# Adding the experts' weighed results to the stored rows in the DMA: a decoder layer on eight cores

## The chip, the cores and the metric

The kernel runs on the eight cores of one Trainium2 chip. Each core takes 4 of the 32 batch elements (256 tokens each, 1,024 tokens per core) and holds all the weights; the cores exchange nothing. The time is the device time of the slowest core in microseconds (us). TensorE multiplies matrices, VectorE, ScalarE and GpSimd work on tiles, SyncE issues plain DMAs, and GpSimd also issues the indirect DMAs, whose rows are found by an index.

## What is computed

A decoder layer in three parts, each followed by a residual and a layer norm. The third part is the one that the change touches:

```python
x = _layernorm(x + attn(x))                  # gated linear attention
x = _layernorm(x + xattn(x, ctx))            # cross attention, 16 heads
# mixture of experts: 8 experts, each token goes to 2
probs = softmax(xf @ gate_w + gate_b)
gates, expert_idx = top_k(probs, 2)
h = relu(einsum('nc,ech->neh', xf, w1) + b1)
expert_out = einsum('neh,ehc->nec', h, w2) + b2
weights = einsum('nk,nke->ne', gates, one_hot(expert_idx, 8))
x = _layernorm(x + einsum('ne,nec->nc', weights, expert_out))
```

## The kernel before

Linear attention runs over the four elements first, then the cross attention over the four elements, with the pairs of heads p = 0 to 7 as the inner loop; each engine has its instructions in an order written out by hand, and semaphores join them. The routing of element n - 1 is laid into the pairs of element n: `route_logits` at p = 2, `route_choice` at p = 3, `route_blocks` at p = 4, `route_slots` at p = 5, `route_weights` at p = 6, all on VectorE between copies out of PSUM (`c_PT`, `c_oT_lo`) and the maxima of the scores (`c_top`). The last element's routing runs after its cross attention, among the first expert blocks. Nearly every routing operation waits for the one before (`link`), and `r.mask` also goes to TensorE, which counts ranks from it.

A slot is a row of `dispatched_rows` in HBM: 23 blocks of 128 rows, each block for one expert, each row 256 values of a token and a word that says where its result belongs. `dispatch` (GpSimd, line 1088) scatters an element's rows to their slots in four indirect DMAs, two tiles of 128 tokens times two experts. A token's two slots are told apart by size: the higher slot goes to `slot[0]`, the lower to `slot[1]`, and `route_weights` finds the probabilities that belong to each. Rows of a block that no token fills carry an index beyond the bounds, and the scatter of the results leaves them out.

The experts' stage (`experts_pass`) works block by block. GpSimd gathers block b (`gather`, line 1888, tile `e_xb`, eight buffers), TensorE transposes it and multiplies by both weights, ScalarE and VectorE copy between, VectorE copies the result to `y_sb` (line 2191, six buffers), and GpSimd scatters it with an indirect DMA to `expert_shares` (line 2002), which has a row for each of a token's two results. On GpSimd scatter(b) and gather(b + 6) follow each other. The first gathers behind the last element's dispatch (blocks 5 to 7) stand behind scatters 0 and 1. At the end SyncE waits for all scatters and loads the shares in eight DMAs (line 1991), having loaded the residual x2 earlier (line 1984); for each group of two tiles VectorE adds both shares, each times its weight, to the residual (`add_shares`, line 2229), takes the statistics (2235, 2242 to 2246), GpSimd makes scale and shift, ScalarE applies them, and SyncE stores the group.

Of the kernel before, what the change touches and what calls it, by code (L numbers as in the profile page):

```python
# [27 lines left out]
P = 128  # L28
# [852 lines left out]
def cross_attention_pass(nc, block, sems, shared, weights, router, experts, x, context, gamma, x_out, finish_before, before):  # L881
# [81 lines left out]
    with ExitStack() as ctx:  # L963
# [38 lines left out]
        res_loaded = sem("res_loaded"); x_stored = sem("x_stored")  # L1002
# [6 lines left out]
        counted = [c_loaded, x_loaded, res_loaded, x_stored, scores, bias_made,  # L1009
# [12 lines left out]
        outr = x_out.rearrange("b (t p) d -> b p t d", p=P)  # L1022
# [3 lines left out]
        def _(sp):  # L1026
# [11 lines left out]

            def residual(n):
# [3 lines left out]
            def store(n):  # L1043
                sp.wait_ge(x2_made, n * TT + TT + 1)
                sp.dma_start(element(outr, n), x2).then_inc(x_stored, 16)
# [18 lines left out]
            sp.wait_ge(x_stored, 16 * B + 1)  # L1064

        @block.gpsimd
        def _(pool):
# [3 lines left out]
            def copy_rows(n):  # L1071
# [3 lines left out]
                nc.gpsimd.iota(rows[:, :, :, D:D + 1].bitcast(I32), pattern=[[router.TOKENS, TOP], [P, TT], [0, 1]], base=n * T,  # L1075
# [4 lines left out]
            def dispatch(n):  # L1080
# [3 lines left out]
                pool.wait_ge(router.slots_made, TOP * (n + 1))  # L1084
                for tt in range(TT):
                    for k in range(TOP):
                        t = n * TT + tt
                        nc.gpsimd.indirect_dma_start(shared.dispatched, bass.IndirectOffsetOnAxis(router.slot[k][:, t:t + 1], 0), rows[:, k, tt, :],
# [332 lines left out]
        def _(ve):  # L1421
# [59 lines left out]
            def normalise(n):  # L1481
                ve.wait_ge(rstd_made, n * 2 + 3)

                ve.wait_ge(x_stored, n * 16 + 1)

                if n > 0:
                    ve.wait_ge(router.sent, 16 * TOP * TT * n)
                    ve.wait_ge(router.rows_made, 2 * n)
# [37 lines left out]
            def route_choice(n):  # L1526
# [9 lines left out]
                link(dve.tensor_copy(r.chosen[:, :, 0:TOP], r.best[:, :, 0:TOP]))  # L1536
                ve.sem_inc(dve_gate, 1)
                for tt in range(TT):
                    ins = dve.match_replace(r.others[:, tt], r.chosen[:, tt], r.prob[:, tt], -1.0)
# [25 lines left out]
            def route_slots(n):  # L1565
# [799 lines left out]
```

## Time and profile before

| what | us |
|---|---|
| median of 3 timed runs (lowest, highest) | 496.06 (496.02, 497.17) |
| the profiled execution | 497.29 |
| its span on the slowest core (core 3) | 495.6 |
| spans of the eight cores | 486.8 to 495.6 |
| TensorE busy in the span | 413.7 (83%) |
| VectorE / ScalarE / GpSimd busy | 326.6 / 205.2 / 164.7 |

Times in the trace count from the first instruction of the core. The cross attention of elements 1, 2 and 3 lies at about 195 to 357 us, the last element's routing at 366 to 377, the expert blocks from 364 to 472, and the end behind that. The waits that matter are read where they stand, since the shares of busy time are means over stages that differ.

### The profile page before, as it was taken

The numbers are of one execution on the slowest core, as the hardware profiler recorded it, in microseconds if no ns is written. First come the engines' busy times: TensorE is split into PE (matmuls) and PEld (weight loads), VectorE is DVE, ScalarE is ACT, GpSimd is POOL, SyncE is SP. The second block draws the span as 40 slices with busy tenths as digits, with TensorE's granted clock in tenths as the row PEclk, the third lists the DMA queues.
The fourth block names the chain that finished last, engine by engine and source line by source line (L and its number), as shares of the span: only waits on it lengthen the run. The fifth ranks groups of instructions, "written<-read, shape, count | busy, mean of one in ns | idle before, by whom it ended". The sixth has DMA issues, their size and how long they took to land.

```text
span 495.6 us, 8174 instructions; the slowest of 8 cores (486.8 to 495.6 us)
## 1 busy us (share of the span) xinstructions
PE 413.7 (83%) x2678; PEld 329.0 (66%) x2678; DVE 326.6 (66%) x840; ACT 205.2 (41%) x545; POOL 164.7 (33%) x276
## 2 busy tenths in 40 slices
PE   4398989878698999999999899985768799999800
PEld 3266767646586789766987689763646688888700
DVE  0959798975576755888388937887858356433344
ACT  4323334434258932874258613876221122222003
POOL 5300202010305511446034531545724545444312
PEclk9789899998799999999999999997878999999955
DMA  6872262424120001100110010699101212311052
GB/s 184 216 130 94 73 173 58 144 75 128 33 68 2 0 2 46 44 24 32 34 44 2 1 45 2 179 300 287 55 25 44 77 58 89 122 61 44 8 169 85
DMA packets 36484, 40.35 MB, mean 81 GB/s; under 512 B 4979, under 2 KB 31860, under 8 KB 36441
## 3 DMA queue, kind: packets, MB, share of 16 engines
q1 hardware_dynamic: 33468, 32.46, 23.2%
q0 software_dynamic: 2976, 7.38, 4.6%
q8 instruction: 23, 0.38, 0.3%
q14 instruction: 17, 0.14, 0.1%
HBM read 25.60 MB, written 11.47 MB: 75 GB/s over the span
## 4 chain that ended last, share of the span: by engine, by line
PE 48%; DVE 16%; issue 4%; ACT 4%; DMA 4%; POOL 4%; another core or an unknown queue 1%; SPq 0%; POOLq 0%; DVEq 0%; ACTq 0%
PE e_yps L68 7%; PE c_ring L61 6%; PE c_ring L63 5%; PE c_ring L62 5%; PE c_score L1179 4%; PE c_ring L1214 3%; PE c_ring L1202 3%; DVE c_top L1438 2%; PE e_hps L62 2%; PE e_hps L61 2%; PE e_hps L63 2%; PE e_tps L2074 2%; ACT c_E L1365 2%; POOL e_xb L1888 1%; DMA e_share<-expert_shares 1%
## 5 line engine op out<-in xcount | busy, mean ns | idle before, releaser
L1100 POOL TENSOR_SCALAR c_E<-c_E,c_recip 128x256 f32<-128x256 f32 x128 | 59.0, 479 | 76.7 <-DVE c_recip L1444 76.7
L1365 ACT ACTIVATE c_E<-c_score,c_bias 128x256 f32<-128x256 f32 x128 | 58.9, 482 | 0.0
L68 PE MATMUL e_yps<-e_w,e_hT 128*128 x184 | 43.5, 380 | 0.0
L1202 PE MATMUL c_ring<-s_ident,c_E 128*128 128x128 f32 x256 | 36.8, 284 | 6.3 <-POOL c_E L1100 4.8
L1438 DVE TENSOR_REDUCE c_top<-c_score 128x4 f32<-128x1024 f32 x32 | 39.1, 1221 | 3.4 <-PE c_score L1179 3.1
L1202 PEld LDWEIGHTS c_ring<-s_ident,c_E 128*128 128x128 f32 x256 | 28.6, 144 | 15.9 <-POOL c_E L1100 10.8
L1214 PE MATMUL c_ring<-c_PT,c_V 128*64 128x256 f32 x256 | 35.6, 405 | 4.0 <-issue 3.6
L2002 POOL DMA_INDIRECT expert_shares<-e_y_sb,e_xb x23 | 24.5, 1067 | 40.7 <-DVE e_y_sb L2191 36.7
L68 PEld LDWEIGHTS e_yps<-e_w,e_hT 128*128 128x128 f32 x184 | 33.2, 191 | 3.9
L462 PE MATMUL g_grp<-g_level_x,g_level_k 128*128 128x256 f32 x128 | 29.8, 381 | 3.3 <-issue 2.4
L462 PEld LDWEIGHTS g_grp<-g_level_x,g_level_k 128*128 128x128 f32 x128 | 24.2, 190 | 9.4 <-issue 5.2
L1888 POOL DMA_INDIRECT e_xb<-dispatched_rows,o_block_rows x23 | 26.4, 1149 | 10.8 <-issue 6.1
L2184 DVE COPY e_hT<-e_tps 128x512 f32<-128x512 f32 x23 | 15.9, 690 | 20.1 <-PE e_tps L2074 19.8
L2141 ACT ACTIVATE e_h_f<-e_hps 128x512 f32<-128x512 f32 x23 | 13.7, 597 | 37.0 <-PE e_hps L63 34.5
L2135 ACT ACTIVATE e_xbT_hi<-e_xps 128x256 fp32r<-128x256 f32 x23 | 8.8, 384 | 47.3 <-PE e_xps L2044 39.6
L1365 ACT ACTIVATION_READ_ACCUMULATOR c_E<-c_score,c_bias 128x1 f32 x128 | 27.6, 215 | 0.0
L363 POOL TENSOR_TENSOR g_rms<-g_msq,s_neg_half 128x2 f32<-128x2 f32 x4 | 2.8, 697 | 74.4 <-DVE g_msq L748 74.4
L2191 DVE COPY e_y_sb<-e_yps 128x256 f32<-128x256 f32 x23 | 9.8, 425 | 26.1 <-PE e_yps L68 14.6
L1357 ACT ACTIVATE c_PT<-c_ring 128x512 f32<-128x512 f32 x32 | 19.2, 600 | 16.4 <-PE c_ring L1202 16.4
L1214 PEld LDWEIGHTS c_ring<-c_PT,c_V 128*64 128x64 f32 x256 | 16.4, 140 | 13.9 <-issue 6.1
L1433 DVE COPY c_PT<-c_ring 128x512 f32<-128x512 f32 x32 | 21.9, 684 | 4.0 <-PE c_ring L1202 3.3
L61 PE MATMUL c_ring<-c_cT_hi,c_wkv_hi 128*128 128x256 f32 x64 | 20.2, 315 | 4.8 <-DVE c_cT_lo L1430 4.6
(265 smaller groups left out, 1165.4 us busy)
## 6 DMA issues: line engine op xcount, KB each, us to landing
e_w_raw<-in_L_ffn_w_dram SPq DMA_DIRECT2D x8, 512.0 KB, 10.6
e_w<-in_L_ffn_w_dram SPq DMA_DIRECT2D x8, 512.0 KB
dispatched_rows<-s_unfilled SPq DMA_DIRECT2D x1, 3036.0 KB, 15.6
c_wkv_raw<-in_L_xattn_w_kv_dram SPq DMA_DIRECT2D x4, 512.0 KB, 6.8
e_share<-expert_shares SPq DMA_DIRECT2D x8, 256.0 KB, 4.6
g_level_x<-g_level_q SPq DMA_DIRECT2D x16, 96.0 KB, 2.3
g_x_in<-in_x_dram SPq DMA_DIRECT2D x4, 256.0 KB, 8.7
g_base_x<-g_base_f SPq DMA_DIRECT2D x16, 64.0 KB, 2.0
```

Source lines behind the costliest of these rows:

```text
L61: nc.tensor.matmul(out, w_at(w.hi), m_at(m.hi), start=first, stop=False, skip_group_check=True)
L62: nc.tensor.matmul(out, w_at(w.hi), m_at(m.lo), start=False, stop=False, skip_group_check=True)
L63: return nc.tensor.matmul(out, w_at(w.lo), m_at(m.hi), start=False, stop=last, skip_group_check=True)
L68: return nc.tensor.matmul(out, w, m, start=first, stop=last, skip_group_check=True)
L462: mm = nc.tensor.matmul(to[:, 256 * m:256 * m + 256], level_k[:, lev, c * T + b * P:c * T + b * P + P], level_x[:, lev, c, :, b * 64:b * 6 ...
L1100: ins = nc.gpsimd.tensor_scalar(e, e, recip[:, p % 4, j, tt:tt + 1], 1.0, ALU.mult, ALU.mult)
L1202: mm = nc.tensor.transpose(to[:, m * P:m * P + P], E[:, p % 4, j, tt, st * P:st * P + P], ident[:])
L1214: mm = nc.tensor.matmul(to[heads, 0:T], V[:, st, p, j, :], PT[:, p % 2, 2 * j + st, :], start=st == 0, stop=st == TT - 1, tile_position=(0 ...
L1365: ins = nc.scalar.activation(E[:, p % 4, j, tt, :], score[:, 2 * (p % 2) + j, tt, :], ACT.Exp, bias=bias[:, p % 4, j, tt:tt + 1], scale=SCALE,
L1438: dve.tensor_reduce(top[:, p % 4], score[:, 2 * (p % 2):2 * (p % 2) + 2], AX.X, ALU.max).then_inc(top_made, 1)
L1888: self.nc.gpsimd.indirect_dma_start(self.xb[:, position % self.XB, :], None, self.shared.dispatched, bass.IndirectOffsetOnAxis(self.router ...
L2002: nc.gpsimd.indirect_dma_start(shares, bass.IndirectOffsetOnAxis(xb[:, b % XB, D:D + 1].bitcast(I32), 0), y_sb[:, b % YB, :], None, bounds ...
```

## The change

The results are weighed when they are copied out of PSUM, and the scatter adds them, in the DMA, to a tensor `sums` in which x2 has been stored. `sums` has one row per token and 128 spare rows, to which the padding rows of a block go. Each scatter waits until the one before has landed, so that two adds to one row cannot cross; the first also waits for the stores of x2 of elements 0 to 2, and the one at block 5 for the last store. For the weight to travel with the row, a token's two slots are told apart by the rank of probability: `route_ranked`, behind `route_choice`, writes the two probabilities into the rows and makes a mask for each rank; `route_weights` goes. The end loads one row per token, without the adds.

```diff
@@ dispatch (GpSimd)
-                pool.wait_ge(router.slots_made, TOP * (n + 1))
+                pool.wait_ge(router.slots_made, n + 1)
+                pool.wait_ge(router.weights_made, n + 1)
@@ routing (VectorE)
-                dve.tensor_scalar(r.mask[:, 0:TT], r.others[:, :, 0:NE], 0.0, None, ALU.is_lt).then_inc(r.mask_made, 1)
+                dve.tensor_scalar(r.mask[:, 0:TT], r.others[:, 1, :, 0:NE], 0.0, None, ALU.is_lt).then_inc(r.mask_made, 1)
+
+            def route_ranked(n):
+
+                dve.tensor_scalar(rows[:, :, :, D + 1].rearrange("p k t -> p t k"), r.best[:, :, 0:TOP], 1.0, None, ALU.mult).then_inc(r.weights_made, 1)
+                link(dve.tensor_copy(r.chosen[:, 0, :, 0:1], r.best[:, :, 0:1]))
+                ve.sem_inc(dve_gate, 1)
+                for tt in range(TT):
+                    ins = dve.match_replace(r.others[:, 0, tt], r.chosen[:, 0, tt], r.prob[:, tt], -1.0)
+                link(ins)
+                link(dve.tensor_scalar(r.ranked[:, 0], r.others[:, 0, :, 0:NE], 0.0, None, ALU.is_lt))
+                ve.wait_ge(r.mask_made, n + 1)
+                link(dve.tensor_tensor(r.ranked[:, 1], r.mask[:, 0:TT], r.ranked[:, 0], ALU.subtract))
...
-                link(dve.scalar_tensor_tensor(out=r.place[:], in0=r.place1[:], scalar=1.0, in1=r.mask[:, 0:TT], op0=ALU.add, op1=ALU.mult))
-                link(dve.tensor_reduce(r.high[:], r.place[:], AX.X, ALU.max))
+                for k in range(TOP):
+                    ins = dve.scalar_tensor_tensor(out=r.place[:, k], in0=r.place1[:], scalar=1.0, in1=r.ranked[:, k], op0=ALU.add, op1=ALU.mult)
+                link(ins)
                 link(dve.tensor_reduce(r.both[:], r.place[:], AX.X, ALU.add))
-                at = slice(n * TT, (n + 1) * TT)
-                dve.tensor_scalar(r.slot[0][:, at], r.high[:], -1.0, None, ALU.add).then_inc(r.slots_made, 1)
-                dve.scalar_tensor_tensor(out=r.slot[1][:, at], in0=r.both[:], scalar=-1.0, in1=r.high[:], op0=ALU.add,
-                                         op1=ALU.subtract).then_inc(r.slots_made, 1)
-
-            def route_weights(n):
...
+                dve.tensor_scalar(r.slot[:, :, n * TT:(n + 1) * TT], r.both[:], -1.0, None, ALU.add).then_inc(r.slots_made, 1)
@@ the scatter (GpSimd)
-                nc.gpsimd.indirect_dma_start(shares, bass.IndirectOffsetOnAxis(xb[:, b % XB, D:D + 1].bitcast(I32), 0), y_sb[:, b % YB, :],
-                                             None, bounds_check=PLACES - 1, oob_is_err=False).then_inc(y_stored[b % YB], 16)
+
+                if b == 0:
+                    pool.wait_ge(router.x_stored, 16 * (BATCH - 1))
+                else:
+                    pool.wait_ge(y_stored[(b - 1) % YB], 16 * ((b - 1) // YB + 1))
+                if b == EARLY:
+                    pool.wait_ge(router.x_stored, 16 * BATCH)
+                nc.gpsimd.indirect_dma_start(sums, bass.IndirectOffsetOnAxis(xb[:, b % XB, D:D + 1].bitcast(I32), 0), y_sb[:, b % YB, :],
+                                             None, bounds_check=TOKENS + P - 1, oob_is_err=True, compute_op=ALU.add).then_inc(y_stored[b % YB], 16)
@@ the result's copy (VectorE)
-                dve.tensor_copy(y_sb[:, b % YB], yps[:, b % 2, 0:D]).then_inc(y_made, 1)
+                dve.tensor_scalar(y_sb[:, b % YB], yps[:, b % 2, 0:D], xb[:, b % XB, D + 1:D + 2], None, ALU.mult).then_inc(y_made, 1)
@@ the end (SyncE, VectorE)
-                for k in range(TOP):
-                    src = shares[k * TOKENS + g * GT * P:k * TOKENS + (g + 1) * GT * P, :]
-                    sp.dma_start(share[:, k * TT + g * GT:k * TT + (g + 1) * GT], src.rearrange("(t p) d -> p t d", p=P)).then_inc(share_loaded[g], 16)
+                src = sums[g * GT * P:(g + 1) * GT * P, :]
+                sp.dma_start(joined[:, group(g)], src.rearrange("(t p) d -> p t d", p=P)).then_inc(joined_loaded[g], 16)
...
-            ve.wait_ge(res_loaded, 32)
-            add_shares(0)
             for g in range(GROUPS):
                 statistics(g)
-                if g + 1 < GROUPS:
-                    add_shares(g + 1)
                 variances(g)
```

On VectorE, in the cross attention of each of elements 1 to 3, this stands behind the probabilities (`r_mask` says which experts were chosen, `c_recip` is the reciprocal that GpSimd waits for, `c_PT` the copy that TensorE waits for). Before:

```order
L1536 COPY r_chosen<-r_best 128x2x2
L1539 MATCH_REPLACE r_others<-r_chosen,r_prob 128x16 x2
L1542 TENSOR_SCALAR r_mask<-r_others 128x16
L1444 RECIPROCAL c_recip<-c_total 128x4
L1433 COPY c_PT<-c_ring 128x4x128
```

And now:

```order
L1534 COPY r_chosen<-r_best 128x2x2
L1537 MATCH_REPLACE r_others<-r_chosen,r_prob 128x16 x2
L1540 TENSOR_SCALAR r_mask<-r_others 128x16
L1544 TENSOR_SCALAR r_rows<-r_best 128x2x2
L1545 COPY r_chosen<-r_best 128x2
L1548 MATCH_REPLACE r_others<-r_chosen,r_prob 128x16 x2
L1550 TENSOR_SCALAR r_ranked<-r_others 128x16
L1552 TENSOR_TENSOR r_ranked<-r_mask,r_ranked 128x16
L1443 RECIPROCAL c_recip<-c_total 128x4
L1432 COPY c_PT<-c_ring 128x4x128
```

The six instructions of the ranking stand between the mask and the reciprocal; in the last element they stand between the mask and the rest of block 2's rows in the same way.

On GpSimd, behind the last element's dispatch, the scatters of blocks 0 to 3 and the gathers among them, with the semaphores that each waits for (`e_y_made` is the result's copy, `e_y_stored` the landing of a scatter). Before:

```order
L2002 DMA expert_shares<-e_y_sb,e_xb 2048x256 [waits e_y_made] x2
L1888 DMA e_xb<-dispatched_rows,o_block_rows 128x264 [waits r_ordered,r_sent]
L1888 DMA e_xb<-dispatched_rows,o_block_rows 128x264 [waits r_ordered] x2
L2002 DMA expert_shares<-e_y_sb,e_xb 2048x256 [waits e_y_made]
L1888 DMA e_xb<-dispatched_rows,o_block_rows 128x264 [waits r_ordered,e_y_stored0,e_x_ps]
```

And now:

```order
L1994 DMA sums<-e_y_sb,e_xb 1152x256 [waits r_x_stored,e_y_made]
L1994 DMA sums<-e_y_sb,e_xb 1152x256 [waits e_y_stored0,e_y_made]
L1884 DMA e_xb<-dispatched_rows,o_block_rows 128x264 [waits r_ordered,r_sent]
L1884 DMA e_xb<-dispatched_rows,o_block_rows 128x264 [waits r_ordered] x2
L1994 DMA sums<-e_y_sb,e_xb 1152x256 [waits e_y_stored1,e_y_made]
L1884 DMA e_xb<-dispatched_rows,o_block_rows 128x264 [waits r_ordered,e_y_stored0,e_x_ps]
```

Nothing has changed places here, but each scatter now waits for the landing of the one before.

## Rows read from the trace of the kernel before

**Rows 1.** Cores: span and mean granted clock of TensorE.
```profile
core 3: 495.6 us, clock 0.928
```

**Rows 2.** Chain that ended last, from 470 us on: start, duration, what.
```profile
470.61 2.12 DMA expert_shares<-e_y_sb,e_xb
...
472.88 0.36 SPq L1991
...
474.31 6.06 DMA e_share<-expert_shares
```

**Rows 3.** Timeline of the end: start, duration, engine, line, operation, out<-in [idle before].
```profile
476.99 1.67 DVE L2229 SCALAR_TENSOR_TENSOR e_acc<-e_share,r_weight,e_acc 128x256 f32<-128x256 f32 x4 [7.15 <-DMA e_share<-expert_shares]
...
487.72 0.74 DVE L2235 BATCH_NORM_STATS2 e_stats<-e_acc 128x6 f32<-128x256 f32 x2
...
488.97 0.16 DVE L2246 TENSOR_SCALAR e_var<-e_mv 128x2 f32<-128x2 f32 x1
```

**Rows 4.** Timeline of VectorE in the cross attention of element 1.
```profile
218.42 0.17 DVE L1536 COPY r_chosen<-r_best 128x4 f32<-128x4 f32 x1
...
219.16 0.17 DVE L1542 TENSOR_SCALAR r_mask<-r_others 128x16 bf16<-128x16 f32 x1
219.24 0.17 DVE L1444 RECIPROCAL c_recip<-c_total 128x4 f32<-128x4 f32 x1
...
228.53 0.42 DVE L1576 SCALAR_TENSOR_TENSOR r_place<-r_first,r_mask 128x16 f32<-128x16 f32 x1
...
229.62 0.68 DVE L1433 COPY c_PT<-c_ring 128x512 f32<-128x512 f32 x1
...
231.15 0.16 DVE L1586 TENSOR_TENSOR r_is_high<-r_place,r_high 128x16 f32<-128x16 f32 x1
...
231.98 0.19 DVE L1590 TENSOR_REDUCE r_weight<-r_part 128x4 f32<-128x32 f32 x1
```

**Rows 5.** Timeline of TensorE in the same stretch.
```profile
230.36 0.65 PE L1202 MATMUL c_ring<-s_ident,c_E 128*128 128x128 f32 x4 [0.52 <-DVE c_PT L1433]
```

**Rows 6.** Chain that ended last, element 3: the dispatch and the gather behind it.
```profile
343.01 4.87 DMA dispatched_rows<-r_rows,r_slot
...
348.69 0.34 POOL e_xb L1888
```

**Rows 7.** Timeline of all engines, last element's routing and the first blocks.
```profile
371.98 0.42 DVE L2177 TENSOR_TENSOR e_xbT_lo<-e_xps,e_xbT_hi 128x256 fp32r<-128x256 f32 x1
...
372.39 0.17 DVE L1550 TENSOR_TENSOR r_rank<-e_route,r_count 128x16 f32<-128x16 f32 x1
...
383.19 0.97 POOL L2002 DMA_INDIRECT expert_shares<-e_y_sb,e_xb  x1 [0.27 <-issue]
...
385.70 0.97 POOL L2002 DMA_INDIRECT expert_shares<-e_y_sb,e_xb  x1 [1.54 <-issue]
...
389.85 0.44 PE L2044 MATMUL e_xps<-s_ident,e_xb 128*128 128x128 f32 x2 [1.65 <-DMA e_xb<-dispatched_rows,o_block_rows]
```

**Rows 8.** Timeline of GpSimd: scatters 4, 10 and 19 to 21.
```profile
401.20 1.71 POOL L2002 DMA_INDIRECT expert_shares<-e_y_sb,e_xb  x1 [3.85 <-DVE e_y_sb L2191]
...
425.77 1.02 POOL L2002 DMA_INDIRECT expert_shares<-e_y_sb,e_xb  x1 [1.78 <-DVE e_y_sb L2191]
...
462.62 0.97 POOL L2002 DMA_INDIRECT expert_shares<-e_y_sb,e_xb  x1 [3.08 <-DVE e_y_sb L2191]
466.50 0.97 POOL L2002 DMA_INDIRECT expert_shares<-e_y_sb,e_xb  x1 [2.91 <-DVE e_y_sb L2191]
468.77 0.97 POOL L2002 DMA_INDIRECT expert_shares<-e_y_sb,e_xb  x1 [1.30 <-DVE e_y_sb L2191]
```

**Rows 9.** Stretches: length, busy us of PE, PEld, DVE, ACT, POOL; PEclk, DMA share, GB/s.
```profile
427.00:427.75 0.75, 0.75 (x5) 0.67 (x4) 0.49 (x1) 0.00 (x0) 0.68 (x1) 1.00 0.26 80
...
470.61:472.73 2.12, 0.00 (x0) 0.00 (x0) 0.00 (x0) 0.00 (x0) 0.97 (x1) 0.92 0.01 0
```

**Rows 10.** The gathers of line 1888: from issue to landing.
```profile
DMA to landing us min/median/max: 2.8/2.8/3.9
```

More of the change, by code:

```diff
@@ L878, in rest_piece, with cross_attention_pass @@
         self.nc.vector.tensor_tensor(at(split.lo), at(split.raw), at(split.hi).bitcast(F32), ALU.subtract).then_inc(self.w_lo, 1)
-def cross_attention_pass(nc, block, sems, shared, weights, router, experts, x, context, gamma, x_out, finish_before, before):
+def cross_attention_pass(nc, block, sems, shared, weights, router, experts, x, context, gamma, finish_before, before):
     B, T, D = x.shape
@@ L1037, in inputs, with store @@
                 sp.dma_start(x_in[:], element(xr, n)).then_inc(x_loaded, 16)
+            def store(n):
+                sp.wait_ge(x2_made, n * TT + TT + 1)
+                sp.dma_start(shared.sums[n * T:(n + 1) * T, :].rearrange("(t p) d -> p t d", p=P), x2).then_inc(x_stored, 16)
             def residual(n):
@@ L1074, in copy_rows @@
                 pool.wait_ge(router.sent, 16 * TOP * TT * n)
-                nc.gpsimd.iota(rows[:, :, :, D:D + 1].bitcast(I32), pattern=[[router.TOKENS, TOP], [P, TT], [0, 1]], base=n * T,
+                nc.gpsimd.iota(rows[:, :, :, D:D + 1].bitcast(I32), pattern=[[0, TOP], [P, TT], [0, 1]], base=n * T,
                                channel_multiplier=1).then_inc(router.rows_made, 1)
@@ L1676, in step @@
                             route_slots(n - 1)
-                        elif p == 6 and not last:
-                            route_weights(n - 1)
-                        elif p == 6:
+                        elif last and p == 6:
                             order_early(n - 1)
@@ L1692, in step @@
                             experts.rest_piece(ve, e)
-                    if last and unit == "h":
-                        route_weights(n - 1)
                     if unit in ("q2", "q3"):
@@ L1753, in __init__ @@
         self.reached = sb("reached", [P, TT, NE, MOST]); self.jumps = self.reached
-        self.first = sb("first", [P, TT, NE]); self.place1 = self.first; self.place = sb("place", [P, TT, NE])
-        self.high = sb("high", [P, TT]); self.both = sb("both", [P, TT])
-        self.slot = [sb(f"slot{k}", [P, B * TT], I32) for k in range(self.TOP)]
-        self.is_high = sb("is_high", [P, TT, NE]); self.is_low = sb("is_low", [P, TT, NE]); self.part = sb("part", [P, self.TOP, TT, NE])
-        self.weight = sb("weight", [P, self.TOP, B * TT])
+        self.first = sb("first", [P, TT, NE]); self.place1 = self.first; self.place = sb("place", [P, self.TOP, TT, NE])
+        self.both = sb("both", [P, self.TOP, TT])
+        self.slot = sb("slot", [P, self.TOP, B * TT], I32)
+        self.ranked = sb("ranked", [P, self.TOP, TT, NE])
         self.EARLY = max(0, -(-(self.TOP * T * (B - 1) - NE * (P - 1)) // P))
@@ L1903, in rest_piece, with experts_pass @@
         self.nc.vector.tensor_tensor(self.W1.lo[:, e], self.W1.raw[:, e], self.W1.hi[:, e].bitcast(F32), ALU.subtract).then_inc(self.w1_lo, 1)
-def experts_pass(nc, block, sems, shared, weights, router, last_element, x, out, w_shape):
-    BATCH, T, D = x.shape
+def experts_pass(nc, block, sems, shared, weights, router, last_element, shape, out, w_shape):
+    BATCH, T, D = shape
     TOKENS = BATCH * T
@@ L1927, in experts_pass @@
     EARLY = router.EARLY
-    shares = nc.dram_tensor("expert_shares", (PLACES, D), F32, kind="Internal").ap()
+    sums = shared.sums
     with ExitStack() as ctx:
@@ L2167, in _ @@
                 for t in range(TT)[group(g)]:
-                    nc.scalar.activation(at(t), at(t), ACT.Identity, bias=shift[:, t:t + 1],
+                    nc.scalar.activation(joined[:, t], joined[:, t], ACT.Identity, bias=shift[:, t:t + 1],
                                          scale=rstd[:, t:t + 1]).then_inc(res_made, 1)
@@ L2219, in _ @@
             run(1, BLOCKS, {1: [last_element["order_rest"], lambda: mark(1), lambda: total(1)], EARLY: [lambda: mark(2)], EARLY + 1: [lambda: total(2)],
[L2220 to L2230 removed]
+                            EARLY + 3: [lambda: mark(3)], EARLY + 4: [lambda: total(3)]})
             def statistics(g):
[L2233 removed]
+                ve.wait_ge(joined_loaded[g], 16)
                 for t in range(TT)[group(g)]:
[L2235 removed]
+                    ins = dve.bn_stats(stats[:, t], joined[:, t])
                 ins.then_inc(tail_chain, 1)
```

75 lines of the change are left out of this document (24 added, 51 removed).

## Prediction

> **What bounds the kernel now.** I read the spans of the cores first [rows 1]: core 3 ends last, and the rows are its trace. Then the chain that ended last, backwards from the end. From the landing of the last scatter (470.61 + 2.12 = 472.73) to the end at 495.6 TensorE has nothing to do: SyncE issues the loads of the shares, they land, VectorE adds and normalises, and the stores follow [rows 2, 3]. Before that, in the blocks of the experts, TensorE sets the pace: GpSimd's scatters stand 4.1 us apart ((425.77 - 401.20) / 6) and wait for VectorE's copy of a result that TensorE made [rows 8]. Between two blocks GpSimd has idle time, so a scatter's own duration lies on no path there. Ahead of the experts, in elements 1 to 3 of the cross attention, the chain runs on VectorE from softmax maxima through the routing to the copy of the last transposed probabilities: the timeline has no idle time on VectorE there, and TensorE waits 0.52 us for that copy [rows 4, 5]. So three things matter: VectorE's routing, the scatters' landings where one now waits for the other, and the end.
>
> **The sum's base.** The profiled execution took 497.29 us, 495.6 of them the span; the median of the three timed runs is 496.06, 1.2 less. I work out a difference and add it to either.
>
> **The end (a gain).** Eight loads of shares become four loads of sums, and sixteen weighted adds go. Before: the first issue is at 472.88, the first weighted add at 476.99, 4.1 us later, and the statistics of the last group begin at 487.72, 15.0 us behind the last landing [rows 2, 3]. After: the first group is one load in place of a pair, so its issue ends 0.4 us sooner and its bytes take half as long: in place of 476.99 - 472.73 = 4.3 us the statistics can begin about 3.5 us behind the last landing. Then VectorE does four groups, one behind the other. A group's statistics to its variance took 487.72 to 489.05 where the next could start (the variance's row at 488.97 and 0.08 to the next issue), 1.33 us [rows 3]; the loads land faster than that (2 MB took until 480.37, so 1 MB is about half as long), so VectorE is the bound and the last group begins at 3.5 + 3 x 1.33 = 7.5 us. What follows (scale, shift, activation, store, 7.9 us to the end) is unchanged. Gain 15.0 - 7.5 = 7.5 us. If group 0 landed as late as the pair did, the gain is 6.7; if a group took 1.0 us in place of 1.33, 8.5.
>
> **Routing on VectorE (a loss).** Ranking adds a scalar multiply of two probabilities, a copy, two MATCH_REPLACE with their loads, a compare and a subtract, right behind the mask and ahead of the reciprocal that frees GpSimd. Copy to mask took 219.16 - 218.42 = 0.74 us [rows 4]; the multiply costs an issue slot (219.24 - 219.16 = 0.08), the compare and subtract about 0.2 each (from 231.15 to 231.98 four such steps took 0.83). Sum 1.22 us. In the slots, the place to copy stretch (228.53 to 229.62, 1.09 us) loses one reduction and one small operation and gains one product: about 0.2 less. So +1.02 us per element. The five operations of the weights that go were 1.0 us too, but they stand behind the copy that TensorE waits for (231.15 against 229.62), and TensorE waits for nothing there; they give nothing back [rows 4, 5]. Elements 1 and 2: 2 x 1.02 = 2.05 us. Element 3: the path continues over the dispatch, which lands 4.87 us after its last start, among the weight loads [rows 6]; if the loads set that landing nothing is lost, if not 1.02 is. I take 0.6. Last element, ahead of the blocks: mask, then the rest of the rows at 371.98, then the rank at 372.39, with no gap [rows 7]: +1.22 for the ranking, -0.19 for the slots, 1.03 us, and the dispatch and with it everything in the experts is later by that. Routing 3.7 us.
>
> **The adding scatter.** Each scatter now waits on GpSimd until the one before has landed; behind the waiting instruction stand the gathers, and behind these TensorE's transposes. Let L be the time from a scatter's start to its landing. How soon a queued indirect DMA starts behind a landing: 348.69 - 347.88 = 0.8 us [rows 6]. So scatters cannot stand closer than L + 0.8. The trace has no adding DMA. Its floor: the last scatter, which moved no bytes at all, needs 2.12 us [rows 2, 9]; the bytes of the scatter at 425.77 lie in the 0.75 us from 427.00 to 427.75, which ends 2.0 us after its start, so a plain one lands by about 2.3 [rows 8, 9]. Its ceiling: a gather, which reads as many rows from HBM, lands after 2.8 [rows 10]; read and then write without any overlap is 2.8 + 2.3 = 5.1. Nearest is a gather (the stored row must be read too) with some of the write stretch left over: 2.8 + 0.3 = 3.1, which I take. The padding rows, dropped before, are now written to spare rows, so the last blocks' scatters are full too.
> - Start: scatter 1 started 2.51 us after scatter 0 (383.19, 385.70) and becomes 3.9: +1.39 us. Gather 5 stands behind it, and TensorE had already waited 1.65 us for it, so all is passed on [rows 7].
> - Blocks: 3.9 is under 4.1, so nothing is lost. Gathers run six blocks ahead, which hides a late one; if that cover were gone, every 0.1 us over 4.1 costs 0.1 us per block.
> - Last blocks: plain starts were 462.62, 466.50, 468.77 and 470.61 [rows 2, 8]. Now 466.52, 470.42, 474.32, and the landing is at 477.42 in place of 472.73: +4.7 us.
>
> The multiply of the result while it is copied, in place of a plain copy of the same size, I cost at 0 within 0.1: between two blocks GpSimd idles 1.78 us waiting for it, so without cover it would show only in the last blocks [rows 8]. The residual loads that go lay beside other work; so does the store of x2, which only has a new target.
>
> **Sum.** Routing 3.7, start 1.4, last blocks 4.7, end -7.5: **+2.3 us**, that is 499.6 for the profiled execution and 498.4 for the median. As a function of L (up to 3.1): 3.7 + (L - 1.7) + (3 L - 4.6) - 7.5.
>
> **The rivals.**
> - *The scatters become the bound* (slower by far). From L = 3.3 on, L + 0.8 passes the 4.1 us of a block, and the 18 gaps from scatter 4 (401.20) to scatter 22 are all that long. With L = 3.7: 401.20 + 18 x 4.5 + 3.7 = 485.9, 13.2 later than 472.73; with the start (2.0), routing and end, +11.3 us, 507.4. At the ceiling of 5.1 it is +39. For it: a read and a write in one, and GpSimd's own row of a scatter is now and then longer (1.71 us at 401.20 against 1.02 at 425.77 [rows 8]), which L would carry. Against: the byte stretch is only 0.75 us of 2.3. The Trainium skill, "DMA: Bandwidth & Descriptors", section "Two DMAs through the same engine are not ordered", tells of read-modify-write packets whose next read started before the earlier write had ended, which speaks against the ceiling; no run here shows it yet.
> - *Only the read is added* (no change). L is a gather's 2.8: 3.7 + 1.1 + 3.8 - 7.5 = +1.1 us, 497.1. For it: an empty scatter takes 2.12 and one with bytes hardly more, so bytes cost little. Beside that stands the same page's section "Anatomy of one DMA — SWDGE (gpsimd) path": about 2.0 us fixed plus bytes at 436 GB/s; an estimate from it for twice 128 KB is 2.6 us, by which the sum would be +0.3; the fixed part agrees with the 2.12 here.
> - *The add is free* (faster). The adding scatter lands as quickly as a plain one, L = 2.3: 3.7 + 0.6 + 2.3 - 7.5 = -0.9, and the loss in element 3 hides behind the weight loads: -1.5; if elements 1 and 2 hide theirs too, -3.6: 492.5 to 494.6. It decides from L below 2.3. For it: the full and the empty scatter differ so little. Against: the gather's 0.5 us more for reading, and no idle time on VectorE in elements 1 and 2.
>
> **How the numbers follow.** Forecast (L 2.9 to 3.3, 497.5 to 499.4) 0.33; scatters bound 0.25; only the read 0.24; free 0.18. Differences under 0.3% (1.5 us) count as none, about what a measurement of this kernel can tell. Slower 0.33 + 0.25 = 0.58, same 0.24, faster 0.18. Range 494 to 508: it leaves out half of "free" below and L above 3.7 above, about 0.2 together.
>
> **What would show it.** In the profile of the changed kernel: starts of the scatters in the middle 4.1 us apart (else the scatters bind); the last three about 3.9 apart; gather 5 some 2.4 us further behind the last element's mask than before; the reciprocal behind the ranking 1.2 us later; from the last landing to the end about 15.4 us in place of 22.8. The prediction fails first if L is not near 3.1: each 0.1 us is 0.4 us below 3.3, and 2 us above.

## The result and the profile after

The changed kernel takes 515.6 us (median of ten runs) beside 496.8 of the kernel before on the same chip: **1.038 times as long, 95% interval 1.036 to 1.041**. The prediction was 498.4 us with a range of 494 to 508. The direction came out, the size did not. In some executions some cores of a die show a lower clock (0.88 in place of 0.92) and take longer; those are left out of all ratios, and where a run, or the kernel before beside it, had hardly any others (half rows, and the first runs of gathers ahead, two late and half residual), only rows of undisturbed cores, or of scatters, are read.

The slowest core of the profiled execution (515.75 us) is another one now [rows 1], and the slack between cores is smaller: 508.5 to 513.7 us, where it was 486.8 to 495.6.

```profile
core 4: 513.7 us, clock 0.926
```

Where the time went is read best by landmarks that both traces have, in the median of the eight cores (starts of VectorE's mask and of GpSimd's scatters; the forecast column is the prediction's own terms, put into these stretches):

| stretch | before | after | change | forecast |
|---|---|---|---|---|
| start to the first mask | 217.3 | 217.9 | +0.6 | 0 |
| elements 1 and 2, mask to mask | 108.6 | 112.0 | +3.4 | +2.05 |
| element 3, to the last mask | 42.4 | 43.5 | +1.1 | +0.6 |
| last mask to scatter 0 | 11.3 | 12.2 | +0.9 | +1.03 |
| scatter 0 to scatter 4 | 15.9 | 21.5 | +5.6 | +1.4 |
| scatter 4 to scatter 22 | 69.4 | 85.9 | +16.5 | +3.7 |
| scatter 22 to the end | 24.4 | 18.9 | -5.5 | -6.5 |

The changes add up to 22.6, more than the 18.8 of the times, because a time is that of the slowest core and the one of before stood 5.8 us over the median of its cores (495.6 against 489.8), the one of now about 2.5. All stretches but the last cost more than forecast or about that, and the two of the scatters make up 22.1 of the 28.1 us lost.

**The scatters.** GpSimd's scatters in the changed kernel, grouped by line: duration of one (least, median, most, in ns), what ended the idle time before them, and issue to landing:

```profile
L1994 POOL DMA_INDIRECT sums<-e_y_sb,e_xb x23: 1548/1586/2272, 386.1 to 494.4; - x23
...
  DMA sums<-e_y_sb,e_xb: 27.6, 13
  DVE e_y_sb L2183: 15.8, 6
...
DMA to landing us min/median/max: 3.6/3.8/5.2
```

Line 1994 is now waiting for its own kind (27.6 us, 13 times) where line 2002 waited for VectorE's copy [rows 8]. GpSimd's own part went from 1.02 to 1.59 us, and L, from start to landing, is 3.8 us where the prediction took 3.1. The chain that ended last shows what follows from it:

```profile
428.56 3.68 DMA sums<-e_y_sb,e_xb
...
432.36 0.53 issue
...
433.10 3.92 DMA sums<-e_y_sb,e_xb
```

A landing at 432.24, 0.86 us until GpSimd has started the next scatter, the next landing: 4.5 to 4.8 us a block in place of 4.1. From scatter 4 to scatter 22 every gap, on all eight cores, is the landing of the scatter before plus 0.82 to 0.86 us. The landings are not all alike: 20 of these 144 took 4.3 to 5.4 us, so their mean is 3.9. Eight of the 20 are scatter 4, with GpSimd's part at 2.27 us; during each of the other twelve a 16 KB load of instructions was under way, as it was during many that were not long, so why these are long is not shown.

**The start.** Behind the dispatch scatter 1 waits for scatter 0, and gather 5 stands behind it. TensorE's timeline there, and its stretches (length, busy us of PE, PEld, DVE, ACT, POOL, then TensorE's clock as a share of 2.4 GHz, DMA share, GB/s):

```profile
395.59 0.69 PE L2036 MATMUL e_xps<-s_ident,e_xb 128*128 128x128 f32 x2 [4.65 <-DMA e_xb<-dispatched_rows,o_block_rows]
...
397.14 3.29 PE L68 MATMUL e_yps<-e_w,e_hT 128*128 x8
...
404.46 1.89 PE L68 MATMUL e_yps<-e_w,e_hT 128*128 x8
```

```profile
390.00:395.00 5.00, 0.94 (x5) 0.48 (x3) 0.48 (x1) 0.00 (x0) 3.69 (x3) 0.81 0.32 53
395.00:400.00 5.00, 4.41 (x14) 3.81 (x15) 1.12 (x2) 0.39 (x1) 3.65 (x3) 0.50 0.43 85
400.00:405.00 5.00, 5.00 (x27) 4.15 (x28) 1.78 (x4) 1.86 (x4) 2.63 (x2) 1.00 0.32 52
```

The wait is 4.65 us in place of 1.65 [rows 7], and behind it the granted clock is 0.50, 1.2 in place of 2.4 GHz: the same eight products take 3.29 us there and 1.89 a little later. So this wait costs its own length and then again what the slow clock adds: scatters 3 and 4 start 0.81 us behind their results, which come that late.

**The ranking.** VectorE in element 1, now with the six instructions between the mask and the reciprocal (before, 0.08 us lay between them [rows 4]), and TensorE's next wait:

```profile
218.36 0.17 DVE L1540 TENSOR_SCALAR r_mask<-r_others 128x16 bf16<-128x16 f32 x1
218.44 0.17 DVE L1544 TENSOR_SCALAR r_rows<-r_best 128x4 f32<-128x4 f32 x1
...
219.44 0.18 DVE L1552 TENSOR_TENSOR r_ranked<-r_mask,r_ranked 128x16 f32<-128x16 bf16 x1
219.65 0.18 DVE L1443 RECIPROCAL c_recip<-c_total 128x4 f32<-128x4 f32 x1
219.75 0.66 DVE L1432 COPY c_PT<-c_ring 128x512 f32<-128x512 f32 x1
```

```profile
221.93 1.73 PE L1201 MATMUL c_ring<-s_ident,c_E 128*128 128x128 f32 x8 [2.28 <-POOL c_E L1099]
```

The ranking is 1.21 us, as forecast. But TensorE's wait for GpSimd's probabilities goes with it, and the clock falls, to 0.50 at 223 to 225 us and to 0.87 in the mean of this stretch:

```profile
215.00:225.00 10.00, 7.65 (x59) 5.84 (x56) 8.96 (x35) 7.03 (x27) 4.52 (x10) 0.87 0.10 29
```

In the kernel before, the clock stays at 1.00 there and the row of the wait reads

```profile
221.50 1.26 PE L1202 MATMUL c_ring<-s_ident,c_E 128*128 128x128 f32 x8 [1.05 <-POOL c_E L1100]
```

so the wait grew by 1.23 us and the eight transposes behind it by 0.47. The element with this fall took 56.5 us from mask to mask, the one without it 55.5 (218.4, 274.9 and 330.4 on core 4), against 54.3 before. The length of the wait alone does not make the fall: in the next element TensorE waits longer in the same place, on all eight cores, and the transposes run at full speed:

```profile
278.49 1.26 PE L1201 MATMUL c_ring<-s_ident,c_E 128*128 128x128 f32 x8 [2.54 <-POOL c_E L1099]
```

**The end.** Loads, the first and the last statistics, the last scaling:

```profile
498.28 1.92 SPq L1976 DMA_DIRECT2D e_joined<-sums  x4
501.48 0.75 DVE L2219 BATCH_NORM_STATS2 e_stats<-e_joined 128x6 f32<-128x256 f32 x2 [16.82 <-DMA e_joined<-sums]
...
505.85 0.75 DVE L2219 BATCH_NORM_STATS2 e_stats<-e_joined 128x6 f32<-128x256 f32 x2
...
508.34 1.09 ACT L2160 ACTIVATE e_joined<-e_joined,e_shift,e_rstd 128x256 f32<-128x256 f32 x2 [0.23 <-POOL e_shift L2026]
```

The last scatter, issued at 494.45, lands at 498.13. From there the first statistics begin 3.35 us later (forecast 3.5), the last group's 7.7 (forecast 7.5; 15.0 before [rows 3]), and the end comes after 15.6 (forecast 15.4, 22.8 before).

### The profile page after: what moved, and what is told of

Same layout as the page of the kernel before. It is cut to its first block, busy times and chain, and to the rows that moved or that the text cites. A ratio compares the mean times of both kernels' runs of the same rounds, so it can differ in the third digit from the quotient of the medians.

```text
span 513.7 us, 8182 instructions; the slowest of 8 cores (508.5 to 513.7 us)
## 1 busy us (share of the span) xinstructions
PE 418.6 (81%) x2670; PEld 331.4 (65%) x2678; DVE 321.7 (63%) x832; ACT 205.9 (40%) x545; POOL 178.3 (35%) x276
## 4 chain that ended last, share of the span: by engine, by line
PE 43%; DVE 13%; DMA 12%; issue 5%; ACT 5%; POOL 3%; POOLq 0%; SPq 0%; DVEq 0%; ACTq 0%
DMA sums<-e_y_sb,e_xb 9%; PE c_ring L61 7%; PE c_ring L62 6%; PE c_ring L63 6%; PE c_score L1178 4%; PE c_ring L1213 4%; PE e_yps L68 4%; PE c_ring L1201 3%; DMA e_xb<-dispatched_rows,o_block_rows 2%; ACT c_E L1364 1%; POOL c_E L1099 1%; DVE c_top L1437 1%; PE c_ring L68 1%; PE g_grp L462 1%; DMA e_joined<-sums 1%
## 5 line engine op out<-in xcount | busy, mean ns | idle before, releaser
L1994 POOL DMA_INDIRECT sums<-e_y_sb,e_xb x23 | 37.0, 1609 | 48.9 <-DMA sums<-e_y_sb,e_xb 27.6
L68 PE MATMUL e_yps<-e_w,e_hT 128*128 x184 | 44.9, 388 | 0.0
L68 PEld LDWEIGHTS e_yps<-e_w,e_hT 128*128 128x128 f32 x184 | 34.3, 197 | 4.4
L1884 POOL DMA_INDIRECT e_xb<-dispatched_rows,o_block_rows x23 | 27.7, 1202 | 9.0 <-issue 6.7
L462 PEld LDWEIGHTS g_grp<-g_level_x,g_level_k 128*128 128x128 f32 x128 | 23.9, 190 | 10.3 <-issue 6.0
L2176 DVE COPY e_hT<-e_tps 128x512 f32<-128x512 f32 x23 | 15.9, 690 | 20.1 <-PE e_tps L2066 20.0
L2183 DVE TENSOR_SCALAR e_y_sb<-e_yps,e_xb 128x256 f32<-128x256 f32 x23 | 11.1, 483 | 26.5 <-PE e_yps L68 26.5
L1213 PEld LDWEIGHTS c_ring<-c_PT,c_V 128*64 128x64 f32 x256 | 16.5, 141 | 13.7 <-issue 6.1
## 6 DMA issues: line engine op xcount, KB each, us to landing
dispatched_rows<-s_unfilled SPq DMA_DIRECT2D x1, 3036.0 KB, 15.6
```

Of the source, the lines that this page charges most:

```text
L68: return nc.tensor.matmul(out, w, m, start=first, stop=last, skip_group_check=True)
L462: mm = nc.tensor.matmul(to[:, 256 * m:256 * m + 256], level_k[:, lev, c * T + b * P:c * T + b * P + P], level_x[:, lev, c, :, b * 64:b * 6 ...
L1213: mm = nc.tensor.matmul(to[heads, 0:T], V[:, st, p, j, :], PT[:, p % 2, 2 * j + st, :], start=st == 0, stop=st == TT - 1, tile_position=(0 ...
L1884: self.nc.gpsimd.indirect_dma_start(self.xb[:, position % self.XB, :], None, self.shared.dispatched, bass.IndirectOffsetOnAxis(self.router ...
L1994: nc.gpsimd.indirect_dma_start(sums, bass.IndirectOffsetOnAxis(xb[:, b % XB, D:D + 1].bitcast(I32), 0), y_sb[:, b % YB, :], None, bounds_c ...
```

## The experiments

The theory after the result: the time is lost because an adding scatter is long, and because each waits for the one before; either without the other costs little. Rivals: the length comes from the wait, the target or the padding rows; the adding traffic holds the blocks up whether anyone waits or not; the loss runs through the gathers that stand behind a waiting scatter. "On 496.8" below is the ratio to the kernel before, times its median.

**Without the adding, with the waits** (e1_plain).

```diff
-  None, bounds_check=TOKENS + P - 1, oob_is_err=True, compute_op=ALU.add)
+  None, bounds_check=TOKENS + P - 1, oob_is_err=True)
```

> The scatter stores its rows in place of adding them (the adding is left out, so of a row's x2 and two results only the last one stored remains); the waits of each scatter for the one before, the target and the padding rows stay. If it is the adding that makes a scatter long (3.8 us from start to landing, GpSimd's own part 1.59 us, one packet of 1 KB per row), it falls back to about 2.3 us and 1.0 us with packets of 4 KB; then 2.3 + 0.8 = 3.1 is under the 4.1 us of a block, the scatters in the middle stand 4.1 us apart, and the time is 497 to 500 us. If the length comes from the new target, the written padding rows or the wait itself, GpSimd's part stays 1.59, the landing 3.6 to 3.8 and the spacing 4.6: 513 to 516 us.

Measured: ratio 1.003 (0.9998 to 1.0064), 498.3 on 496.8. GpSimd's part, and two links of the chain at the end of the blocks, where nothing else is last:

```profile
L1994 POOL DMA_INDIRECT sums<-e_y_sb,e_xb x23: 972/1040/1717, 387.4 to 478.4; - x23
```

```profile
475.14 2.42 DMA sums<-e_y_sb,e_xb
...
478.39 2.43 DMA sums<-e_y_sb,e_xb
```

L is 2.42 us and the spacing there 3.25; in the middle the scatters stand 4.09 apart. Same target, same padding rows, same waits: the length is the adding's. Where it lies, the packets show. One plain scatter (the first line) and one adding one (the second), each with 16 packets under 512 bytes beside those of its rows:

```profile
DMA packets 48, 0.13 MB, mean 53 GB/s; under 512 B 16, under 2 KB 16, under 8 KB 48
```

```profile
DMA packets 144, 0.13 MB, mean 99 GB/s; under 512 B 16, under 2 KB 144, under 8 KB 144
```

Plain, four rows go in one packet of 4 KB: 32 packets. Adding, each row of 1 KB is a packet of its own: 128. A gather goes like the plain scatter (the one behind the adding scatter, 16 + 32 packets):

```profile
DMA packets 48, 0.14 MB, mean 159 GB/s; under 512 B 16, under 2 KB 16, under 8 KB 48
```

Two stretches of the adding scatter at 428.56 and of the plain one at 475.14 (DMA share and GB/s are the last two columns):

```profile
428.56:430.68 2.12, 2.10 (x11) 1.74 (x12) 0.67 (x2) 0.40 (x2) 1.81 (x2) 1.00 0.02 4
430.68:432.24 1.56, 1.56 (x11) 1.42 (x10) 0.69 (x1) 0.58 (x1) 0.82 (x1) 1.00 0.73 95
```

```profile
475.14:476.62 1.48, 0.00 (x0) 0.00 (x0) 0.00 (x0) 0.00 (x0) 0.97 (x1) 1.00 0.00 0
476.62:477.56 0.94, 0.00 (x0) 0.00 (x0) 0.00 (x0) 0.00 (x0) 0.00 (x0) 1.00 0.39 140
```

The adding one begins to move its rows after 2.12 us, the plain one after 1.48, as much later as GpSimd works longer (0.6 us); and it is busy with its packets for 1.56 us in place of 0.94. Together 1.26 us of L.

**Adding, without the waits** (e2_unordered).

```diff
-  else:
-      pool.wait_ge(y_stored[(b - 1) % YB], 16 * ((b - 1) // YB + 1))
...
-  self.sums = nc.dram_tensor("sums", (tokens + P, D), ...)
+  self.sums = nc.dram_tensor("sums", (2 * tokens, D), ...)      # row k * TOKENS + token
```

> The scatter still adds, but each of a token's two results has a row of its own (2 x 1,024 rows), so no scatter waits for the one before; padding rows are left out, as in the kernel before. The end loads the first 1,024 rows only (the second result is left out of the output). If the wait is what costs, the landing stays at 3.6 to 3.8 us and GpSimd's part near 1.59, but the scatters stand 4.1 us apart again and the time is 497 to 500 us, with the routing's loss of 4 to 5 us and the end's gain of 7 left in it. If the adding traffic itself holds the blocks up (HBM, the queue, or 0.57 us more of GpSimd per block), the spacing stays above 4.4 us and the time is 508 us or more.

Measured: ratio 0.999 (0.996 to 1.0014), 496.1, with an end that loads one row per token (17.8 us from scatter 22). GpSimd's scatters are as long as in the changed kernel, and the landing takes as long, but they wait for VectorE again:

```profile
433.47 1.59 POOL L1992 DMA_INDIRECT sums<-e_y_sb,e_xb  x1 [1.16 <-DVE e_y_sb L2181]
435.36 1.04 POOL L1884 DMA_INDIRECT e_xb<-dispatched_rows,o_block_rows  x1 [0.31 <-issue]
437.57 1.59 POOL L1992 DMA_INDIRECT sums<-e_y_sb,e_xb  x1 [1.16 <-DVE e_y_sb L2181]
```

4.10 us apart, and L 3.7 in the median. From scatter 4 to 22 it is 69.4 us as before the change, so the traffic and GpSimd's 0.57 us more per block cost nothing there where nobody waits; that rival falls. The two runs agree: take away the wait or the adding, and most of the scatters' loss is gone. Of the 22.1 us in the two stretches, 1.9 stay in this run (17.7 and 69.4) and 5.4 in e1 (18.8 and 71.9), which the shorter end hides in its time.

**Half of each row** (e7_half_rows): the tensor is 128 columns wide and `y_sb[:, b % YB, 0:D // 2]` is added.

> The changed kernel with half of each row added (128 of 256 columns, 512 bytes, to a tensor of its own; the sums that the end loads hold x2 alone). The number of rows and packets stays. If a scatter's length goes with the packets' number (GpSimd writes one per row, each takes its time whatever it holds), GpSimd's part stays 1.59 us and the landing at 3.5 to 3.7 us, with a spacing of 4.3 to 4.6. If it goes with the bytes that are read and written, the part over the 2.1 us of an empty scatter is halved: a landing by 3.0 us, and the scatters 4.1 us apart.

Measured, on core 0, from GpSimd's timeline; and the landings of all scatters of that core:

```profile
439.87 1.59 POOL L1994 DMA_INDIRECT half_sums<-e_y_sb,e_xb  x1 [1.18 <-DMA half_sums<-e_y_sb,e_xb]
...
443.97 1.59 POOL L1994 DMA_INDIRECT half_sums<-e_y_sb,e_xb  x1 [1.16 <-DMA half_sums<-e_y_sb,e_xb]
...
448.11 1.59 POOL L1994 DMA_INDIRECT half_sums<-e_y_sb,e_xb  x1 [1.21 <-DMA half_sums<-e_y_sb,e_xb]
```

```profile
DMA to landing us min/median/max: 3.2/3.3/4.3
```

Neither theory is whole. GpSimd's part goes with the rows: 1.59 us as with full ones. The rest goes partly with the bytes: L fell from 3.8 to 3.3, more than the packets' theory allowed and less than the bytes' theory asked. At 3.3 + 0.86 = 4.2 the scatters are just over the pace of a block, at the threshold the prediction named (L = 3.3): from scatter 4 to 22 they take 75.8 us, in place of 85.9 with full rows and 69.4 before the change.

**The ranking at pair 6** (e3_late_ranking).

```diff
   elif p == 3:
       route_choice(n - 1)
-      route_ranked(n - 1)
...
-  elif last and p == 6:
-      order_early(n - 1)
+  elif p == 6:
+      route_ranked(n - 1)
+      route_ends(n - 1)        # place, both and slot, cut from route_slots
+      if last:
+          order_early(n - 1)
```

> The ranking and the last four operations of the slots move from the pairs 3 and 5 to pair 6, where the weights stood in the kernel before; the last element keeps its order. The period from mask to mask in elements 1 and 2 went from 54.3 to 55.5 to 56.6 us. If the 1.2 us ahead of the reciprocal cause this, and with the wait of TensorE the fall of its clock that follows (3.4 us at half speed), the period returns to 54.3 to 54.8 us and the time falls by 3 to 4.5 us, to 511 to 512.5. If VectorE is full wherever the ranking stands, at most 1 us returns: 514.5 or more.

Measured: ratio 1.031 (1.029 to 1.034), 512.4, 3.2 less than the changed kernel. Elements 1 and 2 take 107.1 us together, less than the 108.6 of the kernel before. The reciprocal follows the mask at once again, TensorE's wait there is 1.05 us again, and the stretch of 215 to 225 us, which the changed kernel passed at a clock of 0.87, has 1.00 as it had before:

```profile
218.80 0.17 DVE L1540 TENSOR_SCALAR r_mask<-r_others 128x16 bf16<-128x16 f32 x1
218.89 0.17 DVE L1443 RECIPROCAL c_recip<-c_total 128x4 f32<-128x4 f32 x1
```

```profile
215.00:225.00 10.00, 8.87 (x79) 6.20 (x76) 8.89 (x31) 8.12 (x31) 4.96 (x11) 1.00 0.11 29
```

So it is the place, not the work; the four operations of the slots moved too, and no run tells their part from the ranking's. The two elements gained 4.9 us, the time 3.2; 1.0 of the difference was given back among the scatters (22.0 and 86.4 us in the two stretches, against 21.5 and 85.9).

**Gathers ahead of scatter 1** (e6_gather_ahead, and timed anew as e11_ahead_again).

```diff
   scatter(0)
-  scatter(1)
-
   pool.wait_ge(router.sent, 16 * TOP * TT)
   for b in range(EARLY, XB):
       gather(b)
+  scatter(1)
   scatter(2)
```

> The changed kernel with one thing reordered on GpSimd: the three gathers behind the last dispatch stand ahead of scatter 1 in place of behind it. If the landings of the scatters set the blocks, TensorE gets block 5 some 3 to 4 us earlier, but scatter 1 starts later and all others follow it at 4.6 us: 515 to 517 us, no gain. If the loss comes through the gathers that queue behind a waiting scatter, 512 us or less.

> The same kernel as e6_gather_ahead (three gathers ahead of scatter 1), timed anew. On its undisturbed cores the span was 507.6 us in the median of the cores, against 511.2 for the changed kernel, and from scatter 4 on the scatters stood 4.6 us apart without the two longer gaps. If TensorE's wait for gather 5, and its clock that falls behind it, cost time that the scatters' chain does not hide, 511 to 513 us; if the spans of that run were low by chance, 515 to 517.

Measured in the second run: ratio 1.031 (1.027 to 1.035), 512.2, 3.4 less. What the first run's theory had said, no gain, was wrong. TensorE's longest wait for a gather there shrank from 4.65 us to 0.6 on core 1 (who waits, for whom, us, times, longest) and to 1.6 to 2.2 on the others, and its clock stayed at 1.00 from 388 to 403 us on all eight:

```profile
PE e_xps L2036 <- DMA e_xb<-dispatched_rows,o_block_rows: 0.6, 1, 0.6
```

From scatter 0 to 4 it is 20.3 us in place of 21.5, and from 4 to 22 it is 83.0 in place of 85.9: 18 gaps of 4.61. In the changed kernel two gaps behind scatter 4 were longer on core 4:

```profile
407.68 2.27 POOL L1994 DMA_INDIRECT sums<-e_y_sb,e_xb  x1 [2.99 <-DVE e_y_sb L2183]
...
413.12 1.59 POOL L1994 DMA_INDIRECT sums<-e_y_sb,e_xb  x1 [1.81 <-DVE o_block_rows L1611]
...
419.14 1.61 POOL L1994 DMA_INDIRECT sums<-e_y_sb,e_xb  x1 [3.08 <-PE e_xps L2036]
```

The releasers in these rows are inferred, and a late TensorE is not the cause: VectorE had copied the result of the scatter at 419.14 four microseconds earlier (the first row below), and the scatter at 413.12 took 5.2 us to land (the second), which with 0.86 is the gap.

```profile
414.58 0.48 DVE L2183 TENSOR_SCALAR e_y_sb<-e_yps,e_xb 128x256 f32<-128x256 f32 x1 [1.15 <-PE e_yps L68]
```

```profile
DMA to landing us min/median/max: 5.2/5.2/5.2
```

With the gathers ahead, 7 of the 144 gaps are over 5 us in place of 20, and the release takes 0.82 us nearly everywhere: that makes up the 2.9 us. So about 1.2 us of the loss went through gathers that stand behind a waiting scatter; the other gain came from shorter landings, and why they were shorter is not shown.

**Two tensors of sums** (e4_two_sums): even blocks add to the one with x2, odd blocks to one that starts at zero.

```diff
-      pool.wait_ge(y_stored[(b - 1) % YB], 16 * ((b - 1) // YB + 1))
-  nc.gpsimd.indirect_dma_start(sums, ...
+      pool.wait_ge(y_stored[(b - 2) % YB], 16 * ((b - 2) // YB + 1))
+  nc.gpsimd.indirect_dma_start((sums, shared.odd_sums)[b % 2], ...
```

> Even blocks add to one tensor that holds x2, odd blocks to a second one that starts at zero, so a scatter waits for the one two before it; the end loads both and adds them (four loads and four adds more). If the wait is the cause, two blocks are 8.2 us against 3.8 + 0.8 = 4.6, the wait is never last, the scatters stand 4.1 us apart, some 17 us of the blocks and 2 of the start return, and the end gives back 2 to 3: 497 to 500 us. If two adding scatters in flight lengthen each other (landing well over 4.5 us), less than half returns: 506 us or more.

Measured: ratio 1.020 (1.014 to 1.026), 506.7. By the time alone the rival would have it, but not by the scatters:

```profile
430.48 1.59 POOL L1999 DMA_INDIRECT odd_sums<-e_y_sb,e_xb  x1 [1.16 <-DVE e_y_sb L2188]
...
434.57 1.59 POOL L1999 DMA_INDIRECT sums<-e_y_sb,e_xb  x1 [1.16 <-DVE e_y_sb L2188]
```

```profile
DMA to landing us min/median/max: 3.7/3.9/4.8
```

The first rows are GpSimd's timeline, the last one is from the group of the scatters' line. They stand 4.09 apart, L hardly grew, and the two stretches of the scatters take 18.8 and 69.9 us in place of 21.5 and 85.9. The cure's own costs ate the rest: the first mask came some 3 us later than in the changed kernel (219.9 to 223.5 us on the eight cores, against 216.5 to 219.1), since the megabyte of zeros is written at the start, beside the first loads, and GpSimd waits for it there (e10, which writes it later, has 217.8); and from scatter 22 to the end it is 23.9 us in place of 18.9.

**Two tensors, the zeros later, the ranking at pair 6** (e5_two_late, timed anew as e10_two_late_again). The zeros come from a tile of their own during element 1, and the odd sums are loaded as soon as their last block has landed.

> Two tensors of sums and the late ranking together; the zeros of the second tensor are now written during the cross attention of element 1 in place of the start (where they made the first mask 3.5 to 5 us later), and its loads at the end start as soon as its last block has landed. If the losses are those of the order, the ranking and the early zeros, they add up: from the run with two sums at 505.8 us, 4 less for the zeros, 3.4 to 4.5 less for the ranking, 1 less for the earlier loads: 495.5 to 498 us, level with the kernel before. If they overlap (the blocks then wait for something else), 501 or more.

> The same kernel as e5_two_late (two tensors of sums, late zeros, late ranking, early loads of the odd sums), timed anew. On its undisturbed cores the elements took 53.5 us each and the blocks 4.1 us, but the stretch from the last scatter to the end 25.3 us, more than the kernel before. If the adding is worth having once its waits are gone, 496 us or less; if two loads, one add and the longer landing take the end's gain away, 498 to 501, ratio 1.003 to 1.009.

Measured in the second run: ratio 1.001 (0.9989 to 1.0031), 497.3: the parts add up as the first expectation had it, and the time lies between the two cases of the second. The first mask is at 217.8 again, the two elements take 107.1 us, the blocks 69.8; from scatter 22 to the end it is 25.0 us, no less than before the change. With the second tensor to load and to add, nothing is left of the gain at the end.

**What remains without the adding** (e8_half_residual, timed anew as e9_half_again): from the late ranking, with rows of their own and plain scatters, no stored x2, and half of x2 added to each result by VectorE.

```diff
-  dve.tensor_scalar(y_sb[:, b % YB], yps[:, b % 2, 0:D], xb[:, b % XB, D + 1:D + 2], None, ALU.mult)
+  dve.tensor_scalar(y_sb[:, b % YB], xb[:, b % XB, 0:D], 0.5, None, ALU.mult)             # ahead of the wait for y_ps
+  dve.scalar_tensor_tensor(out=y_sb[:, b % YB], in0=yps[:, b % 2, 0:D], scalar=xb[:, b % XB, D + 1:D + 2],
+                           in1=y_sb[:, b % YB], op0=ALU.mult, op1=ALU.add)
```

> What is left of the change without the adding: weighed results and the ranking (at pair 6), but each result is stored plainly in a row of its own, with half of x2 (which the gathered row holds) added to it by VectorE, so the end loads two rows per token and adds them once; x2 is not stored, and no scatter waits for another. From the kernel before: elements 1 and 2 about 0.7 us faster each (53.6 against 54.3 in the run with the late ranking), element 3 and the last one 1.8 slower together, blocks unchanged, the end 2 to 4 faster for 16 weighed adds that become 4 plain ones and the residual loads that go: 493 to 496 us, ratio 0.990 to 0.998 to the kernel before. If VectorE's extra operation per block lengthens the blocks, 500 or more.

> The same kernel as e8_half_residual (plain scatters of weighed results with half of x2 in each, late ranking), timed anew beside the kernel before. On the undisturbed cores of that run the span was 489.3 us in the median of the cores, 492.5 at most, against 489.8 and 495.6 in the profile of the kernel before, and the stretch from the last scatter to the end 21.7 us in place of 24.4. If these stretches set the time, 493 to 496 us, ratio 0.992 to 0.999; if the gain at the end is eaten by the routing and by VectorE's operation per block, 496 to 499, ratio 0.999 to 1.005.

Measured in the second run: ratio **0.994 (0.990 to 0.998)**, 493.8: faster than both kernels, by 0.6% than the one before. The blocks are 69.4 us as before; scatter 22 to the end is 21.7 in place of 24.4, and the two elements 107.1. The first add waits for the loads, and the four groups follow 2.05 us apart (1.33 in the changed kernel):

```profile
477.68 0.69 DVE L2213 TENSOR_TENSOR e_joined<-e_joined,e_second 128x512 f32<-128x512 f32 x1 [8.80 <-DMA e_second<-sums]
478.40 0.75 DVE L2216 BATCH_NORM_STATS2 e_stats<-e_joined 128x6 f32<-128x256 f32 x2
...
479.73 0.68 DVE L2213 TENSOR_TENSOR e_joined<-e_joined,e_second 128x512 f32<-128x512 f32 x1
```

## Why the prediction was wrong, and where it was right

**The step that failed: the adding scatter's L, taken as 3.1 us.** It lay inside the bounds (2.3 to 5.1), but the value was built on a gather, "the stored row must be read too". What the runs show is L = 3.8 in the median and 3.9 in the mean, and it is of another kind: the adding transfer goes out as one packet per row, GpSimd works 1.59 us in place of 1.02 (the same for half rows, e7), and the rows take 0.6 longer to move (partly with bytes). A gather shows neither, as it goes out in 32 packets and takes 1.0 us of GpSimd. The byte stretch of 0.75 us that the prediction held against the rival was short for one more reason: at 80 GB/s [rows 9] it is at most 60 KB, under half of a full scatter's 128. The prediction had GpSimd's longer rows only as an accident of single scatters, and as an argument for the rival.

**From there the rival "the scatters become the bound" holds, chance 0.25.** Its mechanism (e1, e2 and the gaps show it), its threshold and its release time (L + 0.8; 0.82 to 0.86 measured) were right. With L = 3.8 its own sum is 3.7 + 2.1 + (18 x 4.6 + 3.8 - 71.5) - 7.5 = +13.4 us (71.5 is 472.73 - 401.20). In the table's stretches 22.6 were measured, 9.2 more, and these are the terms that were mis-sized besides:
- The start: 5.6 where L = 3.8 gives 2.1. The prediction said that all of the delay of gather 5 is passed on, but not that TensorE's clock falls behind that wait (0.50 for the next block's work).
- Scatter 4 to 22: 16.5 where 18 gaps of 4.6 give 13.4. The formula holds gap by gap, so it is L again, 3.9 in the mean with its long landings, and a release of 0.85 in place of 0.8. TensorE was not late there: on core 4 every result from scatter 5 on was ready 2 us or more before its scatter.
- Elements 1 and 2: 3.4 in place of 2.05. The ranking's 1.21 us were right; the rest is mostly a fall of the clock in the first of them (56.5 against 55.5). e3 takes both away.
- The remaining 1.3 are element 3 (+0.5), the start of the kernel (+0.6, where nothing was changed), the end (+0.3) and the last element (-0.1).

**Right:** the end (15.6 for 15.4), the last element's routing (0.9 for 1.03), the multiply while copying (0.483 us in place of 0.425, hidden), and that gather 5 passes the late scatter 1 on to TensorE. "The add is free" and "only the read is added" fall with L.

The Trainium skill, "DMA: Bandwidth & Descriptors", section "Anatomy of one DMA — SWDGE (gpsimd) path", gave an estimate of 2.6 us for twice 128 KB. For the plain scatter its 2.0 us plus bytes (an estimate of 2.3) agrees with the 2.42 of e1. For the adding one the trace has 3.8, and the measurement decides. The section also calls descriptor generation small and variable; GpSimd's own part of a scatter, the nearest to it that the trace has, was 1.02 us plain and 1.59 adding.

What stays open: why the add goes by single rows, what part of L a row's reading has and what its writing, and why some landings take 4.4 to 5.4 us.

## What to carry to other kernels

A wait that turns independent transfers into a chain should be priced with the whole latency of the transfer and the release behind it, and compared with the pace of the loop: under it the wait cost little here (e1), over it every turn paid. Before an indirect DMA is made to add, measure one by itself, GpSimd's part and its packets too: here a plain one of the same bytes was no guide (2.42 us against 3.8). And small operations belong behind the instruction that another engine waits for: the same work at another pair cost nothing.

## What was not expected of the hardware

- An adding indirect scatter of 128 rows of 1 KB went out as 128 packets where the plain one went as 32 of 4 KB; GpSimd took 1.59 us for it whether rows were 1 KB or 512 bytes, and the landing came after 3.8 and 3.3 us, against 2.42 plain.
- Two adding scatters in flight to different tensors hardly lengthened each other (3.9 in place of 3.8 us in the median), and without any order it was 3.7.
- TensorE's clock was granted at 0.50 behind a wait of 4.65 us at 391 to 395.6 us, and fell behind one of 2.28 us in element 1 too, where the kernel before waited 1.05 us and kept 1.00; but behind one of 2.54 us in element 2 it stayed at 1.00. The element with the fall took 1.0 us more than the one without.
